# Loads of later weights moved into the latent attention's block, and the routing's broadcast reads split in two

## The chip, the cores and the metric

One Trainium2 chip, one core of it. The metric is the device time of one launch in microseconds (us), median over runs. The engines are TensorE (PE in the profile, its weight loads PEld), VectorE (DVE), ScalarE (ACT), GpSimd (POOL) and SyncE (SP, which here only issues DMAs).

## What is computed

Eight residual layers run over x, 32 sequences of 256 tokens with 128 channels, all in f32. Each layer sees a layer norm of x. The parts that matter here are the first, second and fourth layer:

```python
x = x + latent_attention(layernorm(x))       # 16 heads, 32 latent channels, causal softmax
x = x + moe(layernorm(x))                    # 8 experts, top 2, and a shared expert
x = x + linear_attention_small(layernorm(x))
x = x + moe(layernorm(x))                    # the same weights again
x = x + linear_attention_large(layernorm(x))
x = x + expert_choice_ffn(layernorm(x))
x = x + delta_rule_mixer(layernorm(x))
x = x + expert_choice_ffn(layernorm(x))

# in moe, for each token:
scores = softmax(xn @ gate_w.T)              # 8 experts
# keep the two largest, g[e] = score or 0
y = sum_e g[e] * (w2[e] @ (silu(w1[e] @ xn + b1[e]) * (w3[e] @ xn + b3[e])) + b2[e]) + shared(xn)
```

## The kernel before, in words

x stays in SBUF for the whole program as 64 tiles of 128 tokens. The program is a chain of stages. A stage (`Stage`) takes its buffers and semaphores, runs one block in which every engine has its own instruction list, and ends in `__exit__`: GpSimd clears each semaphore of the stage, one instruction each, and then comes a barrier of all engines (line 80). The next stage starts when the slowest engine, SP included, has come to that barrier.

The order at the start of the program is:

- Stage `load`: SP reads x in four parts of 1 MB, ACT reads the constants and the six weights of layer 1 (names `A_...`), DVE takes `bn_stats` of each tile as the parts land (line 2746).
- Stage `norm0` (`finish_stats`): seven short DVE instructions and one ACT square root turn the statistics into mean and 1/deviation (lines 186 to 195). In the same block SP runs `fetch_second`: the DMA issues of all the weights of layers 2 to 5 and 7 (names B, C, E, G), in line 2705. Nothing waits for them here. `wait_second` in stage `norm1`, after layer 1, does.
- Stage `latent` (`latent_attention`): layer 1. PE, ACT, DVE and POOL work in it, SP has nothing. Its first PE instructions multiply weights of layer 1 (line 284), its first DVE instructions are line 619.

The mixture-of-experts layers (`top2_ffn`, named `ffn_b` and `ffn_d`) have a gate stage, a softmax and top-2 stage on DVE, and then the main stage. There the signed routing weights are transposed to rows of experts (`gT`), written to DRAM (`route`, line 872) and read back once for each of 16 groups of 512 tokens, each time broadcast to all 128 partitions: `gB[n % 2]`, 128 x 8 x 512 f32, 2 MB written (line 879). All 16 reads stand in SP's list in order; read n is issued, from n = 2 on, once DVE has done the last `mask` of group n - 2. For each group DVE makes eight scaled inputs (`scale`, line 995), one for each expert, and eight masked factors (`mask`, line 1004). `scale(.., 0)` of the next group stands near the end of the current one. PE runs 28 matmuls of 512 columns and 12 sets of 128 columns for each group; its matmuls on `xs` wait for `scaled`. The lines that wait and start are:

```python
if e == 0:
    vec.wait_ge(gB_in[s].sem, gB_in[s].now(i))
ago(vec, h_ps, n, e - 1 if e >= 4 else e - 3)
vec.scalar_tensor_tensor(xs[:, e % 4, :], gB[s][:, e, :], 0.0, tokens(n), ALU.max, ALU.mult)
```

A group goes: `scale` 0 and 1 and the shared expert's two products (`front`), then `scale` 2 and 3, then for each expert e `mask` e + 1, `second` e (line 1010), `scale` e + 4 and the sum (line 1034).

Of the kernel before, what the change touches and what calls it, by code (L numbers as in the profile page):

```python
# [19 lines left out]
P = 128  # L20
# [128 lines left out]
def residual(sh, vec, c, i, y, done):  # L149


    x = sh.x[:, bass.ds(2 * i, 2), :]
    n = c.mark(vec.tensor_tensor(x, x, y, ALU.add))  # L153
    c.need(n)
    for k in range(2):
        ins = vec.bn_stats(sh.stats[:, bass.ds(2 * i + k, 1), :], sh.x[:, bass.ds(2 * i + k, 1), :])  # L156
    if done is not None:
        ins.then_inc(done.sem, 1)
# [11 lines left out]
def finish_stats(sh, name, on_sync=None):  # L170

    nc = sh.nc
    with Stage(nc, name) as st:
        ch = st.chain()
        var_ready, std_ready = st.semaphore("var_ready", 1), st.semaphore("std_ready", 1)
        dm, var = st.sb("dm", [P, sh.tiles]), st.sb("var", [P, sh.tiles])
        with nc.Block() as block:
            s, mean, rstd = sh.stats, sh.mean[:, 0:sh.tiles], sh.rstd[:, 0:sh.tiles]

            if on_sync:  # L180
                block.sync(on_sync)

            @block.vector
            def _(vec):
                c = Chain(vec, ch)
                vec.tensor_tensor(mean, s[:, :, 1], s[:, :, 4], ALU.add)
                vec.tensor_tensor(var[:], s[:, :, 2], s[:, :, 5], ALU.add)
                c.link(vec.tensor_tensor(dm[:], s[:, :, 1], s[:, :, 4], ALU.subtract))
                c.link(vec.tensor_tensor(dm[:], dm[:], dm[:], ALU.mult))
                c.link(vec.tensor_scalar(dm[:], dm[:], 0.25, LN_EPS, ALU.mult, ALU.add))  # L190
                vec.scalar_tensor_tensor(var[:], var[:], 1.0 / D, dm[:], ALU.mult, ALU.add).then_inc(var_ready.sem, 1)
                c.link(vec.tensor_scalar(mean, mean, 0.5, None, ALU.mult))

                vec.wait_ge(std_ready.sem, 1)
                vec.reciprocal(rstd, var[:])

            @block.scalar
            def _(act):

                act.wait_ge(var_ready.sem, 1)  # L200
                act.activation(var[:], var[:], ACT.Sqrt).then_inc(std_ready.sem, 1)


def latent_attention(sh, w):
# [10 lines left out]
    with Stage(nc, "latent") as st:  # L215
# [61 lines left out]
            return not isinstance(n, int) or n >= 0  # L277

        with nc.Block() as block:

            @block.tensor
            def _(pe):
# [505 lines left out]
def top2_ffn(sh, w, name):  # L788
# [6 lines left out]
    nc, NE, NS, SH = sh.nc, 8, sh.seqs, 2  # L795
    NI, N2, STEPS = NS // 2, 2 * T, NE + 2
    half = sh.tiles // 2
    TL = min(16, half)
    NB, rows = sh.tiles // TL, NE * TL
    with ExitStack() as ctx:  # L800
# [4 lines left out]
        route = nc.dram_tensor(f"{name}_route", [NB, NE, TL * P], F32, kind="Internal").ap()  # L805
# [29 lines left out]
        with Stage(nc, name) as st:  # L835
            touch, gT = st.sb("touch", [P, 1]), st.sb("gT", [rows, NB, P])
            gB = [st.sb(f"gB{s}", [P, NE, N2]) for s in range(2)]
# [3 lines left out]
            X, H, Z = ([st.ps(f"{n}{j}_ps", 512) for j in range(2)] for n in "xhz")  # L841
            ch = st.chain()
            ready, gT_ps, gT_sb = (st.semaphore(n, 1) for n in ("ready", "gT_ps", "gT_sb"))
            stored, gB_in = st.semaphore("stored", 16), [st.semaphore(f"gB{s}_in", 16) for s in range(2)]
            scaled, masked = st.semaphore("scaled", NE, True), st.semaphore("masked", NE, True)
            x_ps, h_ps, act_done = (st.semaphore(n, STEPS, True) for n in ("x_ps", "h_ps", "act_done"))
            t1_done, down, d_taken = (st.semaphore(n, NE, True) for n in ("t1_done", "down", "d_taken"))
# [3 lines left out]
            def ago(eng, sig, n, m):  # L851

                eng.wait_ge(sig.sem, sig.now(n, m) if m > 0 else sig.last(n, m + sig.per))
# [10 lines left out]
            def tokens(n):  # L864
                return xT_all[:, bass.ds(n * N2, N2)]

            with nc.Block() as block:

                @block.sync
                def _(sync):  # L870
                    sync.wait_ge(gT_sb.sem, 1)
                    sync.dma_start(route.rearrange("n e (t s) -> (e t) n s", s=P), gT[:]).then_inc(stored.sem, 16)
                    sync.wait_ge(stored.sem, 16)
                    for n in range(NI):
                        if n >= 2:
                            sync.wait_ge(masked.sem, masked.now(n - 2))
                        t = 4 * n
                        src = route[t // TL, :, t % TL * P:t % TL * P + N2]
                        sync.dma_start(gB[n % 2][:], src.unsqueeze(0).broadcast_to([P, NE, N2])).then_inc(gB_in[n % 2].sem, 16)

                @block.gpsimd
                def _(pool):
# [103 lines left out]
                @block.vector  # L986
                def _(vec):
                    c = Chain(vec, ch)

                    def scale(i, s, e):  # L990
                        n = 2 * i + s
                        if e == 0:
                            vec.wait_ge(gB_in[s].sem, gB_in[s].now(i))
                        ago(vec, h_ps, n, e - 1 if e >= 4 else e - 3)
                        vec.scalar_tensor_tensor(xs[:, e % 4, :], gB[s][:, e, :], 0.0, tokens(n), ALU.max, ALU.mult).then_inc(scaled.sem, 1)

                    def shared(n, k):
                        vec.wait_ge(act_done.sem, act_done.now(n, k + 1))
                        vec.wait_ge(x_ps.sem, x_ps.now(n, k + 1))
                        vec.tensor_tensor(hz[:, k, :], hz[:, k, :], X[k][:], ALU.mult).then_inc(hz_done.sem, 1)  # L1000

                    def mask(n, s, e):
                        vec.wait_ge(t1_done.sem, t1_done.now(n, e + 1))
                        vec.scalar_tensor_tensor(t1[:, e % 4, :], gB[s][:, e, :], 0.0, t1[:, e % 4, :], ALU.is_ge, ALU.mult).then_inc(masked.sem, 1)

                    def second(n, e):
                        vec.wait_ge(down.sem, down.now(n, e + 1))
                        vec.wait_ge(masked.sem, masked.now(n, e + 1))
                        dst = t1[:, e % 4, :] if e else ysum[:]
                        vec.scalar_tensor_tensor(dst, Z[e % 2][:], w["B_b2T"][:, e:e + 1], t1[:, e % 4, :], ALU.add, ALU.mult).then_inc(d_taken.sem, 1)  # L1010

                    def front(i, s):
                        for e in range(2):
                            scale(i, s, e)
                        for k in range(SH):
                            shared(2 * i + s, k)

                    def one(i, s, last=False):
                        n = 2 * i + s
                        c.restart()  # L1020
                        for e in range(2, 4):
                            scale(i, s, e)
                        mask(n, s, 0)
                        for e in range(NE):
                            if e + 1 < NE:
                                mask(n, s, e + 1)
                            second(n, e)
                            if e + 4 < NE:
                                scale(i, s, e + 4)
                            if e:  # L1030
                                vec.wait_ge(d_taken.sem, d_taken.now(n, e + 1))
                                if e > 1:
                                    c.need(m)
                                ins = vec.tensor_tensor(ysum[:], ysum[:], t1[:, e % 4, :], ALU.add)
                                if e < NE - 1:
                                    m = c.mark(ins)
                                else:
                                    ins.then_inc(total.sem, 1)
                        if not last:
                            front(i + s, 1 - s)  # L1040
                        vec.wait_ge(out_ps.sem, out_ps.now(n))
                        for q in range(2):
                            residual(sh, vec, c, 2 * n + q, Y[:, T * q:T * q + T].rearrange("p (a b) -> p a b", a=2), out_read if q else None)

                    front(0, 0)
                    iterations(vec, one)
# [804 lines left out]
def delta_rule_mixer(sh, w):  # L1851
# [22 lines left out]
    with Stage(nc, "delta") as st:  # L1874
# [87 lines left out]
        with nc.Block() as block:  # L1962
# [625 lines left out]


LAYERS = [latent_attention, top2_ffn_first, linear_attention_small, top2_ffn_second,  # L2590
          linear_attention_large, expert_choice_ffn_first, delta_rule_mixer, expert_choice_ffn_second]

# [79 lines left out]
def build(nc, x_in, const_in, weights_in, out):  # L2672
    sh = Shared()
    sh.nc, sh.seqs = nc, x_in.shape[0]
    sh.tiles = x_in.shape[0] * T // P
    with ExitStack() as ctx:
# [26 lines left out]
        def fetch_second(sync):  # L2703
            for k in second:
                sync.dma_start(w[k], weights_in[k]).then_inc(second_sb, 16)

        def wait_second(sync):
            sync.wait_ge(second_sb, 16 * len(second))

# [36 lines left out]
                            vec.bn_stats(sh.stats[:, t, :], sh.x[:, t, :])  # L2746

        for n, layer in enumerate(LAYERS):
            finish_stats(sh, f"norm{n}", {0: fetch_second, 1: wait_second, 4: fetch_late, 5: wait_late}.get(n))
            layer(sh, w)  # L2750
            if n == 4:
                until_large.close()

        with Stage(nc, "store") as st:
            stored = st.semaphore("stored", 16)
# [25 lines left out]
```

## Time and profile before

| | |
|---|---|
| median of 3 runs | 5498.88 us (5494.19 to 5499.66) |
| the profiled execution | 5494.24 us, span 5492.5 us |
| mean granted TensorE clock | 0.952 |
| PE busy | 4771.3 us, 87% of the span |
| DVE busy | 3351.3 us, 61% |
| ACT busy | 2030.0 us, 37% |
| POOL busy | 511.3 us, 9% |
| DMA packets | 72579, 111.06 MB |

Times within the span count from its start. Because stages follow each other behind barriers, a share of busy time over the whole span says little about one stage: each has to be read by itself.

### The profile page before, as it was taken

To read this page: it belongs to the slowest core of one execution; us is meant where nothing else is said; L and a number is where in the kernel's file an instruction comes from. 1 tells how busy PE (TensorE), PEld (TensorE's weight loads), DVE (VectorE), ACT (ScalarE), POOL (GpSimd) and SP (SyncE) were. 2 spreads that over 40 slices of the span, in tenths; PEclk is the share of its full clock that TensorE was granted. 3 is DMA by queue.
4 is the path that set the end of the run, shared out by engine and by line. 5 is a ranking of instruction groups with operands and counts; after the bars stand their busy time and mean duration, and the time that the engine had idled before them with its cause. 6 is when DMAs were issued, how large, how long until landed. Compare 5 with 4: busy or idle time off the path is not lost. (4 is left out here: it accounts for less than half of the span.)

```text
span 5492.5 us, 144028 instructions
## 1 busy us (share of the span) xinstructions
PE 4771.3 (87%) x57896; PEld 3195.2 (58%) x57960; DVE 3351.3 (61%) x6470; ACT 2030.0 (37%) x3674; POOL 511.3 (9%) x458
## 2 busy tenths in 40 slices
PE   5999959989959999999999969997787888866997
PEld 2555524546625558888888847774444444435776
DVE  4555568878868865555555554444666666665443
ACT  2444434446634444444444432221222222223222
POOL 2444400002200000000000000000111111110000
PEclk9999979999979999999999989998999998988999
DMA  2000013320024430000000000000000000000001
GB/s 79 0 0 0 0 48 76 78 44 0 0 48 80 81 69 0 0 0 0 0 0 0 0 1 0 0 0 19 20 20 20 20 20 20 20 11 1 0 0 31
DMA packets 72579, 111.06 MB, mean 20 GB/s; under 512 B 7280, under 2 KB 36176, under 8 KB 71888
## 3 DMA queue, kind: packets, MB, share of 16 engines
q1 hardware_dynamic: 71552, 105.63, 8.8%
q8 instruction: 273, 4.47, 0.3%
q10 hardware_dynamic: 720, 0.67, 0.0%
q14 instruction: 34, 0.28, 0.0%
HBM read 82.07 MB, written 4.72 MB: 16 GB/s over the span
## 5 line engine op out<-in xcount | busy, mean ns | idle before, releaser
L1547 DVE SCALAR_TENSOR_TENSOR large_f<-large_qk_ps,large_e 128x512 f32<-128x512 f32 x257 | 177.8, 692 | 437.5 <-ACT large_e L1507 437.5
L1394 PE MATMUL large_o_ps<-large_v,large_A 128*128 128x65 f32 x3072 | 395.6, 278 | 4.1
L1394 PEld LDWEIGHTS large_o_ps<-large_v,large_A 128*128 128x128 f32 x3072 | 362.1, 191 | 38.3 <-issue 10.8
L499 ACT ACTIVATE latent_probs<-latent_ring 128x1024 f32<-128x1024 f32 x192 | 186.1, 1021 | 222.0 <-PE latent_ring L386 222.0
L1558 DVE TENSOR_TENSOR large_A<-large_scores,large_mask 128x768 f32<-128x768 f32 x256 | 242.9, 949 | 7.3 <-PE large_scores L1394 7.3
L584 DVE TENSOR_REDUCE latent_part<-latent_ring 128x8 f32<-128x1024 f32 x132 | 154.9, 1215 | 148.8 <-PE latent_ring L362 148.8
L2018 PE MATMUL delta_wide_bank<-delta_xT,delta_wtap 128*128 128x512 f32 x408 | 218.7, 667 | 28.8 <-DVE delta_outs L2400 19.2
L1394 PE MATMUL large_scores<-large_f 64*128 64x256 f32 (+1 forms) x2048 | 238.2, 349 | 0.0
L1505 ACT ACTIVATE large_neg<-large_qk_ps 128x512 f32<-128x512 f32 x257 | 153.4, 597 | 217.6 <-PE large_qk_ps L1394 217.6
L1394 PEld LDWEIGHTS large_scores<-large_f 64*128 64x128 f32 x2048 | 181.3, 186 | 86.1 <-issue 74.3
L1516 ACT COPY large_yT<-large_yT_ps 128x256 f32<-128x256 f32 x256 | 95.3, 372 | 357.1 <-PE large_yT_ps L1455 357.1
L1724 PE MATMUL ffn_h_h_ps<-ffn_h_xin,weights_in_turn 128*128 128x128 f32 x1024 | 153.8, 296 | 27.3 <-DVE ffn_h_selp L1807 26.5
L542 POOL TENSOR_SCALAR_AFFINE_SELECT latent_probs<-latent_probs 128x1024 f32<-128x1024 f32 x128 | 142.3, 1136 | 346.2 <-ACT latent_probs L499 344.6
L1724 PE MATMUL ffn_f_h_ps<-ffn_f_xin,weights_in_turn 128*128 128x128 f32 x1024 | 149.2, 290 | 27.3 <-DVE ffn_f_selp L1807 26.5
L1507 ACT ACTIVATE large_e<-large_neg 128x512 f32<-128x512 f32 x257 | 161.8, 630 | 8.0
L1394 PE MATMUL large_qk_ps<-large_xT,large_wqp 128*128 128x256 f32 x514 | 156.5, 386 | 1.6 <-DVE large_f L1547 1.1
L1724 PEld LDWEIGHTS ffn_h_h_ps<-ffn_h_xin,weights_in_turn 128*128 128x128 f32 x1024 | 133.0, 203 | 41.4 <-issue 31.7
L408 PEld LDWEIGHTS latent_out_ps<-latent_probs,latent_v_pad 128*32 128x32 f32 x3072 | 95.8, 109 | 102.5 <-POOL latent_probs L542 76.1
L1823 DVE COPY ffn_h_selT<-ffn_h_selT_ps 128x256 f32<-128x256 f32 x128 | 54.4, 425 | 165.3 <-PE ffn_h_selT_ps L1730 160.2
L1823 DVE COPY ffn_f_selT<-ffn_f_selT_ps 128x256 f32<-128x256 f32 x128 | 54.4, 425 | 164.4 <-PE ffn_f_selT_ps L1730 158.1
L1394 PE MATMUL large_qk_ps<-large_xT,large_wkp 128*128 128x256 f32 x514 | 153.3, 380 | 0.0
L2018 PEld LDWEIGHTS delta_chain_bank<-delta_Q,delta_Vt 32*32 32x32 f32 x8192 | 85.0, 107 | 116.2 <-issue 114.9
(499 smaller groups left out, 11198.3 us busy)
## 6 DMA issues: line engine op xcount, KB each, us to landing
ffn_b_gB<-ffn_b_route SPq DMA_DIRECT2D x16, 2048.0 KB, 15.4
ffn_d_gB<-ffn_d_route SPq DMA_DIRECT2D x16, 2048.0 KB, 15.3
delta_prod<-delta_v_f SPq DMA_DIRECT2D x272, 70.0 KB
weights_in_turn<-F_w_dram SPq DMA_DIRECT2D x2, 2048.0 KB, 11.0
out_dram<-x SPq DMA_DIRECT2D x1, 4096.0 KB, 15.9
consts<-const_dram ACTq DMA_DIRECT2D x1, 514.5 KB, 3.8
weights_in_turn<-B_w1T_dram SPq DMA_DIRECT2D x1, 512.0 KB, 3.6
weights_in_turn<-B_w3T_dram SPq DMA_DIRECT2D x1, 512.0 KB, 4.3
```

Source lines behind the costliest of these rows:

```text
L408: ins = pe.matmul(O[32 * (g % 4):32 * (g % 4) + 32, at:at + 128], v_pad[s][:, tk, GROUPS * SLOT * t + SLOT * g:GROUPS * SLOT * t + SLOT * ...
L499: act.activation(probs[u][:, 8 * p:8 * p + 8, :], pair(T_SLOT[u][p]), ACT.Exp, scale=SCALE).then_inc(expd.sem, 1)
L542: pool.affine_select(at, at, [[0, 8], [1, P]], ALU.is_ge, 0.0, base=0, channel_multiplier=-1).then_inc(masked.sem, 1)
L584: ins = vec.tensor_reduce(out, pair(S_SLOT[u][p]).rearrange("p (j r) t -> p j r t", r=4), AX.X, ALU.max)
L1394: return pe.matmul(out, lhsT, rhs, start=start, stop=stop, **k)
L1505: act.activation(neg[:, p % 2, :], QK[:], ACT.Relu, scale=-1.0).then_inc(neg_ready.sem, 1)
L1507: act.activation(e[:, p % 2, :], neg[:, p % 2, :], ACT.Exp, scale=-1.0).then_inc(elu_in.sem, 1)
L1547: vec.scalar_tensor_tensor(f[:, p % 2, :], QK[:], 0.0, e[:, p % 2, :], ALU.max, ALU.add).then_inc(f_ready.sem, 1)
L1558: vec.tensor_tensor(A[:, p % 2].rearrange("p a (b t) -> p a b t", b=3), S[:, 1024 * (p % 2):1024 * (p % 2) + 1024].rearrange("p (a b t) -> ...
L1724: ins = pe.matmul(H[e % 2][:, P * m:P * m + P], w["F_w1"][:, w0:w0 + P], xin[:, :, e, :], start=True, stop=True)
L1823: vec.tensor_copy(selT[:, e % 3, :], TR[:, 0:T]).then_inc(turned_sb.sem, 1)
L2018: return pe.matmul(out, lhsT, rhs, start=start, stop=stop, skip_group_check=True)
```

## The change

It has two parts.

1. `fetch_second` is no longer given to `finish_stats` of `norm0`. It is hung on the block of the latent attention as SP's program there. The DMAs, their order and the wait for them in `norm1` are the same.
2. Each broadcast read of the routing becomes two, experts 0 to 3 and experts 4 to 7, each 1 MB with its own semaphore. DVE waits for the first ahead of `scale` of expert 0 and for the second ahead of `scale` of expert 4. Each of the two stages has two semaphores more, so 21 in place of 19.

The rest of the kernel, the delta mixer of layer 7 too, is untouched.

```diff
         with nc.Block() as block:
+            if sh.on_sync:
+                block.sync(sh.on_sync)
...
-            stored, gB_in = st.semaphore("stored", 16), [st.semaphore(f"gB{s}_in", 16) for s in range(2)]
+            stored, gB_in = st.semaphore("stored", 16), [[st.semaphore(f"gB{s}_in{q}", 16) for q in range(2)] for s in range(2)]
...
                         t = 4 * n
-                        src = route[t // TL, :, t % TL * P:t % TL * P + N2]
-                        sync.dma_start(gB[n % 2][:], src.unsqueeze(0).broadcast_to([P, NE, N2])).then_inc(gB_in[n % 2].sem, 16)
+                        for q in range(2):
+                            e = slice(NE // 2 * q, NE // 2 * q + NE // 2)
+                            src = route[t // TL, e, t % TL * P:t % TL * P + N2]
+                            sync.dma_start(gB[n % 2][:, e, :], src.unsqueeze(0).broadcast_to([P, NE // 2, N2])).then_inc(gB_in[n % 2][q].sem, 16)
...
                         n = 2 * i + s
-                        if e == 0:
-                            vec.wait_ge(gB_in[s].sem, gB_in[s].now(i))
+                        if e % (NE // 2) == 0:
+                            sig = gB_in[s][2 * e // NE]
+                            vec.wait_ge(sig.sem, sig.now(i))
...
+        sh.on_sync = fetch_second
+
...
-            finish_stats(sh, f"norm{n}", {0: fetch_second, 1: wait_second, 4: fetch_late, 5: wait_late}.get(n))
+            finish_stats(sh, f"norm{n}", {1: wait_second, 4: fetch_late, 5: wait_late}.get(n))
```

## Rows read from the trace of the kernel before

**Rows 1.** Busy time by stretch: length, each engine's busy us, PEclk, DMA share, GB/s.

```profile
27.00:42.00 15.00, 0.00 (x0) 0.00 (x0) 0.00 (x0) 0.00 (x0) 0.00 (x0) 1.00 1.02 312
784.00:1200.00 416.00, 416.00 (x1236) 206.55 (x1236) 360.63 (x605) 191.21 (x283) 0.00 (x0) 1.00 0.31 73
```

**Rows 2.** Timeline of norm0 and the latent stage's start: start, length, instruction, [idle before].

```profile
23.89 0.36 SPq L2705 DMA_DIRECT2D weights_in_turn<-B_gateT_dram  x1
...
25.71 0.55 DVE L195 RECIPROCAL rstd<-norm_var 128x64 f32<-128x64 f32 x1 [0.29 <-ACT norm_var L201]
...
40.72 0.43 SPq L2705 DMA_DIRECT2D G_wo<-G_wo_dram  x1
42.01 0.20 POOL L549 MEMSET latent_minus<- 128x128 f32 x1 [41.50 <-POOLq L80]
...
42.05 0.36 DVE L619 TENSOR_REDUCE latent_lane<-consts 128x1 f32<-128x4 f32 x4 [15.78 <-PEq L80]
```

**Rows 3.** The same timeline where stage norm1 ends.

```profile
700.69 0.55 DVE L195 RECIPROCAL rstd<-norm_var 128x64 f32<-128x64 f32 x1 [0.29 <-ACT norm_var L201]
702.12 0.12 POOL L668 MEMSET ffn_b_gate_wide<- 128x32 f32 x1 [6.53 <-POOLq L80]
```

**Rows 4.** Line 2746's DVE time, with x loading and after it: length, busy, PEclk, DMA share, GB/s.

```profile
8.60:19.00 10.40, 9.16 (x47) 1.00 1.03 284
19.50:23.20 3.70, 3.19 (x16) 1.00 0.00 0
```

**Rows 5.** DMA view from 45 to 120 us: GB/s in 40 slices, queue 8.

```profile
GB/s 0 0 0 0 0 0 0 0 0 0 0 0 0 0 0 0 0 0 13 0 0 4 0 0 0 0 0 9 0 0 0 0 9 0 0 0 0 0 0 9
...
q8 instruction: 4, 0.07, 0.4%
```

**Rows 6.** The read of the routing in ffn_b by tile: us from issue to landing.

```profile
DMA to landing us min/median/max: 14.9/15.4/27.4
```

**Rows 7.** Timeline of ffn_b's first group.

```profile
763.43 65.94 SPq L879 DMA_DIRECT2D ffn_b_gB<-ffn_b_route  x4
...
779.09 1.29 DVE L995 SCALAR_TENSOR_TENSOR ffn_b_xs<-ffn_b_gB,ffn_b_xT_all 128x512 f32<-128x512 f32 x2 [21.23 <-DMA ffn_b_gB<-ffn_b_route]
...
787.79 0.68 DVE L995 SCALAR_TENSOR_TENSOR ffn_b_xs<-ffn_b_gB,ffn_b_xT_all 128x512 f32<-128x512 f32 x1
...
806.61 1.28 DVE L995 SCALAR_TENSOR_TENSOR ffn_b_xs<-ffn_b_gB,ffn_b_xT_all 128x512 f32<-128x512 f32 x2
```

**Rows 8.** DMA view from 763 to 779 us, GB/s in 40 slices of 0.4 us.

```profile
GB/s 4 0 0 51 189 179 174 148 195 159 108 174 92 113 164 179 154 56 210 138 174 159 174 148 123 148 184 143 123 200 148 164 92 179 148 184 138 307 394 410
```

**Rows 9.** Timeline of ffn_d's first group.

```profile
1581.46 0.99 SPq L879 DMA_DIRECT2D ffn_d_gB<-ffn_d_route  x2
...
1596.65 1.29 DVE L995 SCALAR_TENSOR_TENSOR ffn_d_xs<-ffn_d_gB,ffn_d_xT_all 128x512 f32<-128x512 f32 x2 [20.43 <-DMA ffn_d_gB<-ffn_d_route]
```

**Rows 10.** Timeline of SP and DVE for ffn_b's third read.

```profile
802.29 0.36 SPq L879 DMA_DIRECT2D ffn_b_gB<-ffn_b_route  x1
...
833.33 1.28 DVE L995 SCALAR_TENSOR_TENSOR ffn_b_xs<-ffn_b_gB,ffn_b_xT_all 128x512 f32<-128x512 f32 x2
```

**Rows 11.** Busy time by stretch inside ffn_b's first wait: columns as in rows 1.

```profile
766.00:770.00 4.00, 0.00 (x0) 0.00 (x0) 0.00 (x0) 0.03 (x1) 0.00 (x0) 1.00 0.66 146
770.00:771.00 1.00, 0.00 (x0) 0.00 (x0) 0.00 (x0) 0.00 (x0) 0.00 (x0) 0.71 0.49 152
771.00:779.00 8.00, 0.00 (x0) 0.00 (x0) 0.00 (x0) 0.00 (x0) 0.00 (x0) 0.50 0.59 187
779.00:784.00 5.00, 2.96 (x4) 1.42 (x5) 3.74 (x7) 0.69 (x1) 0.00 (x0) 0.50 0.58 186
784.00:785.00 1.00, 1.00 (x3) 0.48 (x3) 0.65 (x1) 0.37 (x1) 0.00 (x0) 0.97 0.44 150
```

**Rows 12.** Timeline of DVE where the latent stage ends.

```profile
695.97 0.49 DVE L156 BATCH_NORM_STATS2 stats<-x 128x6 f32<-128x128 f32 x2
698.88 1.28 ACT L201 ACT_TABLE_LOAD   x1 [5.55 <-PEq L80]
```

## The prediction

> **What bounds the kernel now.** The program is a chain of stages behind barriers, so I read the busy time by stretch first, looking for stretches that the change touches and in which no engine works. There are three. The first is 27 to 42 us, where PE, DVE, ACT and POOL do nothing for 15.00 us while the DMA engines are full [rows 1]. The timeline says who is waited for [rows 2]: DVE's last instruction of norm0 ends at 25.71 + 0.55 = 26.26 us, but SP goes on issuing weight loads until 40.72 + 0.43 = 41.15 us (34 of them from 23.89 us on, 0.51 us apart), and the latent stage's POOL starts at 42.01. DVE's idle time ahead of line 619 is 15.78 us. Nobody needs the weights, only SP's arrival at the barrier.
>
> The second and third stretches stand at the head of the main stage of each mixture-of-experts layer. In ffn_b the first broadcast read is issued at 763.43 and `scale` of expert 0 starts at 779.09, with 21.23 us of idle DVE ahead of it [rows 7]; in ffn_d it is 1581.46 and 1596.65, with 20.43 us [rows 9]. That is 15.66 and 15.19 us of waiting for 2 MB of which the first `scale` needs an eighth. Further on in the stage PE is busy in all of the 416 us and DVE in 360.63 of them, 87% [rows 1]: there only work on PE's path would count.
>
> **Part 1, the loads moved.** It takes 34 issues out of norm0 and puts the same 34 into SP's empty list in the latent stage. norm0 then ends with DVE at 26.26 us. What the barrier and the clearing of norm0's three semaphores take shows in norm1, where SP has only a satisfied wait: from 700.69 + 0.55 = 701.24 to the next stage's POOL at 702.12, 0.88 us [rows 3]. So the latent stage starts at 26.26 + 0.88 = 27.14 in place of 42.01: 14.87 us less. The issues themselves then run from about 27.1 to 44.4 us and the data lands by about 48 us; their cover is the latent stage, which lasts until 696.46 us [rows 12], and their consumer's wait is behind it, in norm1. No other SP work is moved past them. If that cover were gone they would cost what they cost now.
>
> What is new is that the latent stage's first 20 us run beside full DMA engines. The nearest rows are `bn_stats` of x: 47 of them take 9.16 us with a DMA share of 1.03 and 16 take 3.19 us with a share of 0.00 [rows 4], 0.195 and 0.199 us each, so SBUF writes by DMA cost a DVE instruction nothing. Instruction fetch could meet the weights on the DMA engines, but the first fetch of queue 8 shows at about 79 us [rows 5], 37 us after the stage's start; in the new kernel that is about 64 us, 16 us after the last weight. I take 0 and keep 1 us as the other end.
>
> **Part 2, the read in halves.** What matters is when the first half has landed. Adding up the slices from 763 us [rows 8], the whole 2.10 MB have been moved by about 778.0, and `scale` starts 1.1 us later; half of it, 1.05 MB, by 771.3. With the same 1.1 us the first half is ready at 772.4, which is 6.7 us earlier. A second way: reads 1 and 2 are issued about 0.6 us apart and the first lands after 15.4 us, the second after 27.4 [rows 6], so 2 MB more take 12.6 us and 1 MB 6.3 us. I take 6.5 us for ffn_b and, since its wait is a little shorter, 6.4 for ffn_d: 12.9 us. The ends: at x's rate of 284 GB/s [rows 4] the second MB would take only 3.7 us and that would be all that is saved; at most it is half of 15.66, 7.8 us.
>
> Is something else late next? The second half lands when the whole did, at about 779.1 to 779.4. `scale` of expert 4 comes 8.70 us after that of expert 0 (787.79 after 779.09 [rows 7]), so at 772.6 + 8.7 = 781.3: covered by about 2 us, and what is saved can't pass 8.7 us. Read 2 lands at 764.0 + 27.4 = 791.4 and its first `scale` moves from 806.61 to 800.1: covered by 8.7 us. From read 3 on nothing waits: it is issued at 802.29, needed at 833.33 [rows 10], 31.0 us for 15.4. SP issues 16 more DMAs for each stage at 0.36 us and has nothing behind them.
>
> DVE executes one more wait for each group, 32 in all, for a semaphore that is long up. With DVE idle in 13% of the steady stretch [rows 1] I take 0; at 0.05 us each it would be 1.6 us. Two more semaphores for each stage are cleared at its end. From DVE's last instruction of the latent stage (696.46) to the next stage at 698.88 are 2.42 us with 27 semaphores [rows 12] against 0.88 with 3: 0.064 us each, 4 of them 0.26 us.
>
> The clock: PE stops at about 765.4 and its granted clock falls from 1.00 to 0.50 (2.4 to 1.2 GHz) between 770 and 771; it comes back at about 784, some 3 us after work does [rows 11]. PE would start again at about 774.5, still after the fall, so that restart costs the same as now, within 1 us either way for each stage.
>
> **Sum.** 14.87 + 6.5 + 6.4 - 0.26 = 27.5 us. From the profiled execution's 5494.24 us (its span is 5492.5) that is 5466.7. This execution was as fast as the fastest of the three runs and 4.6 us under their median of 5498.88; from the median it is 5471.4. I forecast 5470. The ends of the terms (13.9 to 14.9, twice 3.7 to 7.8, less 0.3 and up to 1.6) give 19.4 to 30.2 us less, so the likeliest case's own range is 5464 (30.2 from the profiled execution) to 5479 (19.4 from the median).
>
> Weighed against the Trainium skill: on rows 8 the read moves at some 145 GB/s. "DMA: Bandwidth & Descriptors", in "Rules for kernel authors", advises coalescing and at least 1 MiB per DMA, and its section "Anatomy of one DMA" gives a fit of 2.0 us and bytes over 436 GB/s (for DMAs issued from GpSimd). An estimate by that page has the whole at 6.8 us and a half at 4.4, so 2.4 us saved in each stage and 19.4 in all, 5475 from the profiled execution. The trace disagrees with the fit, at 15.4 us for the whole.
>
> **Rivals.** All times from the profiled execution; the median lies some 4.6 higher.
>
> A, the second MB is cheap: the read's slow rate belongs to its beginning, and the rest goes at x's 284 GB/s. For it: the rate rises to 307, 394 and 410 GB/s in the last slices [rows 8]; against it: these are slices in which the second read, of other addresses, has begun. Saved: 14.87 + 2 x 3.7 - 0.26 = 22.0, so 5472. Chance 0.07.
>
> B, the halves run together and land together, so the first `scale` waits as long as now. For it: both are in the queues within 0.5 us. Against it: today read 1 lands after 15.4 us with read 2 behind it, as long as the median of the reads that have nothing behind them, and read 2 after 27.4 [rows 6]. Then only part 1 is left: 14.87 - 0.26 = 14.6, so 5479.6. Chance 0.07.
>
> C, part 1 is partly given back: the latent stage's start, weight traffic beside it, runs slower, by late instruction or table loads. For it: a DMA share of 1.02 in 27 to 42 us [rows 1]. Against it: rows 4 and 5. If the 20 us beside the traffic took half as long again, 10 us would be lost: 27.5 - 10 = 17.5, so 5476.7. Chance 0.06. A page's rule bears on it. The same page of the Trainium skill says in "Queues, rings and completion order" that a DMA engine goes round its queues packet by packet, so a fetch would wait for some weight packets and not for all of them; no row here shows a fetch beside them.
>
> D, the slower side: a broadcast read costs by partitions written, not by bytes, so that each half takes as long as the whole, 15.4 us. For it: the read moves at half of x's rate, so bytes are not its only limit. Against it: nothing measured here splits it. The first `scale` would start as now, the second half would be 763.43 + 30.8 - 787.79 = 6.4 us late, and then 14 groups would need 30.8 us of reads in a period of 806.61 to 833.33, 26.7 us [rows 7, 10]: 4.1 us each, 57 us. Twice 64 less 14.6 is 113 us more, 5607. It decides from about 13.5 us for a half on (2 x 13.5 - 24.36 late at first and 14 x 0.3 later make 7 us for each stage, as much as part 1 gives). Chance 0.02.
>
> **How the numbers follow.** My forecast has 0.75, A 0.07, B 0.07, C 0.06, D 0.02, and 0.03 is for a shift of the whole program that no row shows. A measurement here can tell some 0.2%, 11 us, from no change. The forecast and A lie clear of that, B by 3.6 us and C by 6.5, so faster has 0.91 (all of the forecast and A, 0.09 of B and C); within 0.2% has 0.06 (the rest of B and C and part of the unexplained shift), slower 0.03. The range takes the forecast's own, A and most of C, and reaches 3 us below for runs as quick as the quickest: 5461 to 5481.
>
> **What the changed kernel's profile would show.** The latent stage's first instructions at about 27.1 us, the 34 SP issues of `fetch_second` beside them, and the stage as long as now (42.01 to 696.5, 654.5 us); a first broadcast read of 1 MB landing after about 9 us and 16 us for the second; DVE's wait ahead of the first `scale` 14.7 us in ffn_b and 14.0 in ffn_d; no wait of DVE for a DMA at expert 4 or in later groups; a stage of the same period of 26.7 us. I'd be wrong if the latent stage were longer than 655.5 us (C), if the first `scale` still came 15 us after the issue (B), or if SP's issues in the main stage drifted behind 26.7 us (D).

## The result and the profile after

| | before | after |
|---|---|---|
| median | 5499.82 us (6 runs, 5494.19 to 5512.19) | 5474.69 us (6 runs, 5471.23 to 5482.31) |
| ratio | | 0.9951, 95% interval 0.9940 to 0.9961 |
| profiled execution | 5494.24 us | 5471.23 us, span 5469.5 |
| PE busy, DVE busy | 4771.3, 3351.3 us | 4782.9, 3348.9 us |
| mean granted TensorE clock | 0.952 | 0.953 |

The kernel became faster by 25 us by the medians (27 by the ratio), 23.0 by the two profiled executions. The forecast was 5470 us, with 27.5 us to be gained. The interval of the ratio spans 21 to 33 us, so the total alone can't test a term of the sum; the stages have to.

Part 1. The timeline of norm0 and of the latent stage's start and end in the changed kernel, which answers to rows 2 and 3 (start, length, instruction, idle time before it):

```profile
25.52 0.55 DVE L195 RECIPROCAL rstd<-norm_var 128x64 f32<-128x64 f32 x1 [0.29 <-ACT norm_var L201]
26.78 0.36 SPq L2710 DMA_DIRECT2D weights_in_turn<-B_gateT_dram  x1
26.78 0.20 POOL L551 MEMSET latent_minus<- 128x128 f32 x1 [26.27 <-POOLq L80]
...
26.82 0.36 DVE L621 TENSOR_REDUCE latent_lane<-consts 128x1 f32<-128x4 f32 x4 [0.75 <-PEq L80]
...
43.56 0.80 SPq L2710 DMA_DIRECT2D G_wo<-G_wo_dram  x1
...
686.85 0.12 POOL L670 MEMSET ffn_b_gate_wide<- 128x32 f32 x1 [6.29 <-SPq L666]
```

DVE's idle time ahead of its first latent instruction is 0.75 us where it was 15.78 [rows 2]. The 34 issues now run beside the stage's work. The same 15 us by busy time, for rows 1's first line (length, busy time of PE, PEld, DVE, ACT, POOL, PEclk, DMA share, GB/s):

```profile
27.00:42.00 15.00, 7.81 (x23) 4.59 (x24) 2.26 (x7) 6.49 (x21) 5.25 (x23) 1.00 0.92 250
```

The DMA engines are nearly as full as before (share 0.92 and 250 GB/s, where it was 1.02 and 312), and every engine works. From its first POOL instruction to that of the next stage the latent stage and norm1 take 660.07 us; before it was 702.12 - 42.01 = 660.11 [rows 2, 3].

Part 2. The first group of ffn_b, for rows 7 (timeline), with the landing times of all 32 reads by tile, for rows 6:

```profile
748.29 35.16 SPq L883 DMA_DIRECT2D ffn_b_gB<-ffn_b_route  x6
...
757.95 1.29 DVE L1000 SCALAR_TENSOR_TENSOR ffn_b_xs<-ffn_b_gB,ffn_b_xT_all 128x512 f32<-128x512 f32 x2 [15.22 <-DMA ffn_b_gB<-ffn_b_route]
...
768.03 0.68 DVE L1000 SCALAR_TENSOR_TENSOR ffn_b_xs<-ffn_b_gB,ffn_b_xT_all 128x512 f32<-128x512 f32 x1
```

```profile
DMA to landing us min/median/max: 9.2/14.6/25.8
```

And that of ffn_d, for rows 9:

```profile
1561.35 3.16 SPq L883 DMA_DIRECT2D ffn_d_gB<-ffn_d_route  x4
...
1571.02 1.29 DVE L1000 SCALAR_TENSOR_TENSOR ffn_d_xs<-ffn_d_gB,ffn_d_xT_all 128x512 f32<-128x512 f32 x2 [14.91 <-DMA ffn_d_gB<-ffn_d_route]
```

The reader sees `scale` of expert 0 start 9.66 us after the first issue (15.66 before) and 9.67 us (15.19 before), and `scale` of expert 4 with no idle time put down to a DMA. But that second `scale` comes 10.08 us after the first one, where it came 8.70 us after it [rows 7]. The busy time by stretch shows at which clock PE worked (columns as above), for rows 11:

```profile
754.00:755.00 1.00, 0.00 (x0) 0.00 (x0) 0.00 (x0) 0.00 (x0) 0.00 (x0) 1.00 0.30 121
755.00:756.00 1.00, 0.00 (x0) 0.00 (x0) 0.00 (x0) 0.00 (x0) 0.00 (x0) 0.73 0.23 94
756.00:760.00 4.00, 0.10 (x1) 0.10 (x1) 2.05 (x4) 0.00 (x0) 0.00 (x0) 0.50 0.61 169
760.00:764.00 4.00, 4.00 (x5) 1.74 (x6) 2.34 (x4) 0.89 (x2) 0.00 (x0) 0.50 0.90 223
764.00:765.00 1.00, 1.00 (x2) 0.34 (x1) 0.00 (x0) 0.48 (x1) 0.00 (x0) 0.50 0.70 270
765.00:766.00 1.00, 1.00 (x3) 0.47 (x2) 0.00 (x0) 0.58 (x1) 0.00 (x0) 0.65 0.42 152
```

PE restarts at 759.9 and works at 1.2 GHz until about 765.7, 5.8 us; before, it restarted at 781.0 and was back at 2.4 GHz at 784.0, 3.0 us. In ffn_d the same stretch was 4.7 us before and is 5.1 now. It would be natural to blame the earlier restart for this; the kernels of the experiments show that it isn't the cause (section on why the prediction held).

Where the 23.0 us went, stretch by stretch, from the two traces:

| stretch | before | after | gained |
|---|---|---|---|
| load, to the table load of norm0 | 23.90 | 23.70 | 0.2 |
| norm0, to the latent stage's POOL | 18.11 | 3.08 | 15.0 |
| ffn_b: first issue to first `scale` | 15.66 | 9.66 | 6.0 |
| ffn_b: the rest, to the small attention | 436.3 | 437.9 | -1.5 |
| ffn_d: first issue to first `scale` | 15.19 | 9.67 | 5.5 |
| ffn_d: the rest, to the large attention | 437.2 | 437.5 | -0.4 |
| large attention's start to the store of the output | 3442.1 | 3444.3 | -2.2 |
| all else (latent stage, gates, small attention) | | | 0.4 |

### The profile page after: what moved, and what is told of

It reads as the page before. It is cut to its first block and busy times, and to the rows that moved or that the text cites. A ratio compares the mean times of both kernels' runs of the same rounds, so it can differ in the third digit from the quotient of the medians.

```text
span 5469.5 us, 144132 instructions
## 1 busy us (share of the span) xinstructions
PE 4782.9 (87%) x57960; PEld 3202.0 (59%) x57960; DVE 3348.9 (61%) x6470; ACT 2031.2 (37%) x3674; POOL 511.9 (9%) x458
## 5 line engine op out<-in xcount | busy, mean ns | idle before, releaser
L2023 PE MATMUL delta_wide_bank<-delta_xT,delta_wtap 128*128 128x512 f32 x408 | 214.2, 656 | 29.9 <-DVE delta_outs L2405 19.2
L1729 PEld LDWEIGHTS ffn_f_h_ps<-ffn_f_xin,weights_in_turn 128*128 128x128 f32 x1024 | 132.3, 202 | 41.4 <-issue 31.7
```

Source lines behind the costliest of these rows:

```text
L1729: ins = pe.matmul(H[e % 2][:, P * m:P * m + P], w["F_w1"][:, w0:w0 + P], xin[:, :, e, :], start=True, stop=True)
L2023: return pe.matmul(out, lhsT, rhs, start=start, stop=stop, skip_group_check=True)
```

## The experiments

Stage lengths from the profiles of all of them are in one table at the end of this section. Every ratio is against the kernel before, timed on the same chip. Diffs are cut at the dots.

**Part 1 alone.** The broadcast reads are whole again:

```diff
-                        for q in range(2):
-                            e = slice(NE // 2 * q, NE // 2 * q + NE // 2)
...
+                        sync.dma_start(gB[n % 2][:], src.unsqueeze(0).broadcast_to([P, NE, N2])).then_inc(gB_in[n % 2].sem, 16)
...
```

> The kernel before with the loads moved and the broadcast reads whole. My theory: all of part 1 is SP's arrival at the barrier of norm0, so the latent stage starts about 15.0 us earlier and the total falls by 14.6 to 15.2 us, ratio about 0.9973; the two first waits of DVE for the routing stay at 21.2 and 20.4 us. Rival (C of the prediction, traffic slows the latent stage): the stage from its first to the next stage's first instruction is longer than 656.9 us of the kernel before, and the total falls by under 12 us.

Median 5488.47 us, ratio 0.9973 (0.9960 to 0.9986), which is 14.9 us of 5501.84. The latent stage starts at 27.0 us and the two waits are 21.3 and 21.3 us. The interval is wide, 8 to 22 us; the start of the stage is what shows the 15. The latent stage and norm1 took 661.5 us, 1.3 more than before, but they took 661.6 in the run of part 2 alone too, where no weights are loaded beside them. So no loss to the traffic shows.

**Part 2 alone.** The loads are back in norm0:

```diff
-            finish_stats(sh, f"norm{n}", {1: wait_second, 4: fetch_late, 5: wait_late}.get(n))
+            finish_stats(sh, f"norm{n}", {0: fetch_second, 1: wait_second, 4: fetch_late, 5: wait_late}.get(n))
```

> The kernel before with the reads in halves and the loads where they were. My theory: the first scale comes 9.7 us after the first issue in both stages, 6.0 and 5.5 us sooner, and 1.0 to 2.5 us are given back at PE's restart at the half clock, so the total falls by 9 to 11 us, ratio about 0.998. Rival (the parts depend on each other, or the halves gain by something else than the first wait): the sum of this run's gain and that of part 1 alone misses the whole change's 25 us by more than 5.

Median 5488.87 us, ratio 0.9977 (0.9967 to 0.9986), 12.7 us, a little more than expected; the two main stages together are 11.1 us shorter than before. The sum of the two parts by their ratios, 27.5 us, is close to the whole change's 27. No effect of one part on the other shows, within intervals of several us.

**Both halves awaited at expert 0.**

```diff
-                        if e % (NE // 2) == 0:
-                            sig = gB_in[s][2 * e // NE]
-                            vec.wait_ge(sig.sem, sig.now(i))
+                        if e == 0:
+                            for sig in gB_in[s]:
+                                vec.wait_ge(sig.sem, sig.now(i))
```

> The changed kernel, but DVE waits for both halves ahead of expert 0. My theory: the whole gain of part 2 is that the first half is enough to start, so the first scale comes 15 to 15.7 us after the first issue as before, and the kernel is 9 to 12 us slower than the changed one. Rival (two DMAs in flight move the 2 MB faster than one): the first scale comes 14 us or less after the issue, and part of the gain stays.

Its timeline in ffn_b:

```profile
747.67 3.42 SPq L883 DMA_DIRECT2D ffn_b_gB<-ffn_b_route  x4
...
763.52 1.29 DVE L1000 SCALAR_TENSOR_TENSOR ffn_b_xs<-ffn_b_gB,ffn_b_xT_all 128x512 f32<-128x512 f32 x2 [21.40 <-DMA ffn_b_gB<-ffn_b_route]
```

15.85 us after the issue, 15.5 in ffn_d. Median 5483.28, ratio 0.9967 (0.9953 to 0.9981): 8.6 us over the changed kernel's median, a little less than the 9 to 12 expected; the interval overlaps that of part 1 alone. Splitting moves nothing faster; the second half lands when the whole did. Only the earlier start counts.

**Weights issued later in the latent stage.**

```diff
-            if sh.on_sync:
-                block.sync(sh.on_sync)
+            @block.sync
+            def _(sync):
+                sync.wait_ge(y_turned.sem, 1)
+                sh.on_sync(sync)
```

> The changed kernel, but SP issues the weights of later layers only once the latent stage is under way (after its first sequence's output is turned, some 65 us in), so that its start has no traffic beside it. My theory: weight traffic costs the start nothing, so the time from the stage's first instruction to its first maximum on DVE stays 19.2 us and the total stays within 1 us of the changed kernel's. Rival (traffic slows the start): the start shortens by 1 to 5 us and the total falls by as much.

The first weight is now issued at 86.55 us. Median 5472.26, ratio 0.9948 (0.9931 to 0.9964), the same as the changed kernel's. The first maximum of the latent stage in this kernel, and then in the changed one, by timeline of DVE:

```profile
46.16 1.22 DVE L588 TENSOR_REDUCE latent_mx<-latent_ring 128x8 f32<-128x1024 f32 x1 [10.43 <-PE latent_ring L366]
```

```profile
45.99 1.23 DVE L586 TENSOR_REDUCE latent_mx<-latent_ring 128x8 f32<-128x1024 f32 x1 [10.21 <-PE latent_ring L364]
```

Both stages began at 26.8 us. With no traffic beside it the start is not shorter (19.4 us against 19.2), and the stage with norm1 takes 660.2 us against 660.1: rival C is out.

**Quarters.** Four reads of two experts for each group, waits at experts 0, 2, 4 and 6:

```diff
-                        for q in range(2):
-                            e = slice(NE // 2 * q, NE // 2 * q + NE // 2)
+                        for q in range(4):
+                            e = slice(NE // 4 * q, NE // 4 * q + NE // 4)
...
```

> The changed kernel with the broadcast reads in quarters, two experts each, and DVE's waits at experts 0, 2, 4 and 6. My theory (landing time is a start of some 3 us plus bytes at 6.2 to 6.6 us for each MB, in the order of issue): the first quarter is there 6.3 to 6.8 us after the issue, the second about 9.7 us, and scale of expert 2, 2.4 us after that of expert 0, waits up to 1 us. Then 2 to 3 us less for each stage, 4 to 6 in all, ratio about 0.994 against the kernel before. Rival (a fixed cost for each DMA that the halves hid): the first quarter lands at 8 us or later and nothing is gained.

```profile
749.26 10.33 SPq L883 DMA_DIRECT2D ffn_b_gB<-ffn_b_route  x8
...
755.50 1.29 DVE L1000 SCALAR_TENSOR_TENSOR ffn_b_xs<-ffn_b_gB,ffn_b_xT_all 128x512 f32<-128x512 f32 x2 [11.80 <-DMA ffn_b_gB<-ffn_b_route]
759.50 1.29 DVE L1000 SCALAR_TENSOR_TENSOR ffn_b_xs<-ffn_b_gB,ffn_b_xT_all 128x512 f32<-128x512 f32 x2 [1.52 <-DMA ffn_b_gB<-ffn_b_route]
```

The first `scale` comes 6.24 us after the issue (5.56 in ffn_d), a little sooner than the 6.3 to 6.8 expected, and expert 2 then waits 1.52 us, more than the 1 expected. The two main stages are 8.2 us shorter than in the changed kernel's profile. Median 5467.75, ratio 0.9933 (0.9917 to 0.9950), whose interval overlaps the changed kernel's. From 6.24, 9.66 and 15.85 us for 0.5, 1 and 2 MB an estimate of this read's landing is a start of some 3 us and some 6 to 6.5 us for each MB, in the order of issue.

**Reading from distinct addresses.** The halves are read from x in DRAM in place of the routing, so DVE scales by other values and the output is not the layer's; first with the pieces of a partition behind one another (the first `x_flat` line), then 2 KB pieces apart (the second):

```diff
-                            src = route[t // TL, e, t % TL * P:t % TL * P + N2]
+                            src = sh.x_flat[:, e, :]
...
+    sh.x_flat = x_in.rearrange("s t d -> (s t d)").rearrange("(p e n) -> p e n", p=P, n=512)
+    sh.x_flat = x_in.rearrange("s t d -> (s t d)").rearrange("(e p n) -> p e n", p=P, n=512)
```

> The changed kernel, but each half is read from x in DRAM, other addresses for every partition, in place of the routing that all partitions read; same bytes, same 2 KB pieces, so DVE scales by other values. Theory that the broadcast source (all 16 DMA engines on the same few KB) is what holds the read at 145 GB/s: the first half lands about 5.5 us after the issue in place of 9.2 (1.05 MB at x's 284 GB/s and 1.8 us around it), first scale some 4 us earlier in each stage. Rival (the descriptors or the writes into SBUF limit it): 9 us as in the changed kernel.

The first `scale` came 4.7 us after the issue. But the DMA view showed fewer packets than 2 KB pieces would make, so two things had changed at once, and the expectation's "same 2 KB pieces" did not hold. The second run separates them:

> As the run that read x in place of the routing (DVE scales by other values), but with every 2 KB piece apart from the next, since there the four pieces of a partition lay behind one another in DRAM and were moved as one: its packets were larger as well as its addresses distinct, and its first scale came 4.7 us after the issue. Theory that the shared source of a broadcast is the limit: the first scale comes about 5 us after the issue here too, and the DMA engines move over 280 GB/s. Rival (2 KB pieces are the limit): 9 us or more and about 145 GB/s, as in the changed kernel.

The DMA view of 748 to 760 us, GB/s in 40 slices of 0.3 us, of this run and of the changed kernel, whose first reads are issued at 749.17 and 748.29:

```profile
GB/s 292 292 104 0 0 0 0 48 96 246 266 259 375 416 416 341 253 259 273 321 403 396 416 362 369 314 369 430 423 389 389 423 410 403 375 403 403 369 403 382
```

```profile
GB/s 0 0 0 0 96 184 191 177 150 177 191 130 191 171 157 48 109 177 157 102 7 177 184 143 137 0 123 205 157 164 184 143 212 150 177 184 123 109 55 335
```

The first `scale` is 5.74 us after the issue, and the same 2 KB pieces move at 318 GB/s from 751 to 754 us and 392 from 754 to 760, where the changed kernel's read moves at 149 (749.5 to 758 us). So neither the pieces' size nor the writing of them is the limit; the source is. That its limit is the sharing, all partitions reading the same few KB, is the likely reading and not fully shown: the source is also another tensor, an input in place of one written some 2 us before, and no run broadcast a part of x. The two kernels had medians of 5464.93 and 5471.16 us, ratios 0.9930 (0.9910 to 0.9950) and 0.9939 (0.9913 to 0.9964).

**PE kept at work in the first wait.**

```diff
                     pe.wait_ge(gT_sb.sem, 1)
+                    for _ in range(10):
+                        pe.matmul(Y[:], ident, xT_all[:, 0:N2], start=True, stop=True, skip_group_check=True)
                     iterations(pe, one)
```

> The changed kernel with ten more 512-column f32 matmuls on PE, into a PSUM bank that is overwritten later, in each stage's first wait. My theory (what part 2 gave back, 1.4 us in ffn_b and 0.6 in ffn_d, and more that both kernels lose, is PE's restart at 1.2 GHz): the granted clock stays at 1.00, the time from scale 0 to scale 4 of the first group falls from 10.1 and about 10.3 us to some 7 to 8.7, and the total by 2 to 6 us. Rival (the restart is bound by DVE and ACT): that time stays and the total too.

The total missed by far: 5554.74 us, ratio 1.0094 (1.0077 to 1.0110). In ffn_d the restart did what was expected (`scale` 0 to 4 in 7.21 us, 9.73 in the changed kernel), and the clock stayed up:

```profile
1563.00:1572.00 9.00, 9.00 (x22) 4.06 (x21) 0.00 (x0) 1.20 (x2) 0.00 (x0) 0.98 0.78 128
1572.00:1574.00 2.00, 1.68 (x4) 0.38 (x2) 1.17 (x2) 0.00 (x0) 0.00 (x0) 1.00 1.02 163
1574.00:1575.00 1.00, 0.22 (x1) 0.22 (x2) 1.00 (x3) 0.00 (x0) 0.00 (x0) 1.00 1.07 170
1575.00:1577.00 2.00, 2.00 (x5) 0.83 (x5) 1.78 (x4) 0.81 (x2) 0.00 (x0) 1.00 1.02 154
```

In ffn_b it fell to 0.50 at 761 to 762 us all the same, after a pause of 2.17 us without a matmul, and `scale` 4 came after 8.91 us. The loss came from elsewhere: the delta mixer, layer 7, with the same instructions, took 1292 us, 85 more. In ffn_b the pause is the one ahead of this line of PE:

```profile
760.87 1.83 PE L907 MATMUL ffn_b_x_ps<-ffn_b_xs,weights_in_turn 128*128 128x512 f32 x2 [2.17 <-DVE ffn_b_hz L1007]
```

PE's idle time in the mixer for which the profile shows no releaser ("issue"; total us, times, longest), in the changed kernel and then in this one:

```profile
PE delta_chain_bank L2023 <- issue: 79.1, 73, 2.8
PE delta_wide_bank L2023 <- issue: 16.8, 16, 1.7
PE delta_wide_bank L2030 <- issue: 13.4, 6, 2.5
PE delta_chain_banks L2023 <- issue: 9.2, 13, 1.8
```

```profile
PE delta_chain_bank L2025 <- issue: 133.8, 88, 2.8
PE delta_wide_bank L2032 <- issue: 31.5, 6, 5.7
PE delta_wide_bank L2025 <- issue: 7.3, 12, 1.7
PE delta_chain_banks L2025 <- issue: 2.3, 5, 0.9
```

That is 118.5 us and then 174.9, 56 us more; PE's busy time in the mixer also grew, from 945.1 to 969.6 us with the same number of matmuls. The mixer is the stage in which 249 of the changed kernel's 273 instruction packets are fetched. This kernel fetches 279.

**Quarters with eight of those matmuls.**

```diff
+                    for _ in range(8):
+                        pe.matmul(Y[:], ident, xT_all[:, 0:N2], start=True, stop=True, skip_group_check=True)
```

> Quarters and eight of the same matmuls together, as the candidate for a kernel faster than both. If both gains are there and add: 6 to 11 us under the changed kernel, ratio about 0.9935 against the kernel before. If either theory fails, only the other's share; if the matmuls, 0.85 us each, last longer than the shortened wait, up to 1 us is lost again in each stage.

Median 5554.95, ratio 1.0096 (1.0079 to 1.0113), where 6 to 11 us under the changed kernel were expected. The main stages are the shortest of all, 441.3 and 441.9 us, and the delta mixer takes 1298.

**Ten short matmuls at the end of each main stage.** They change neither the wait nor the clock there, only how many instructions lie ahead of the delta mixer:

```diff
                     iterations(pe, one)
+                    for _ in range(10):
+                        pe.matmul(X[0][:, 0:32], ident, xT_all[:, 0:32], start=True, stop=True, skip_group_check=True)
```

> The changed kernel with ten extra matmuls on PE (32 columns each, their result unused) at the end of each mixture-of-experts main stage, so as many more PE instructions ahead of the delta mixer as the ten of the earlier run had, but not in the first wait and some 1 us of work in each stage. Theory that the 85 us lost in the delta mixer came from where PE's instructions lie (248 instruction packets are fetched in that stage, PE waits for its own issue): the delta mixer takes some 1290 us in place of 1207 here too, total about 5555. Rival (the warm clock or the work in the wait did it): the delta mixer stays at 1205 to 1214 us and the total is 1 to 3 us over the changed kernel's.

Median 5561.5 of two runs (5549.81 and 5573.2), ratio 1.0113 (1.0079 to 1.0147). The busy time by stretch of the delta mixer in this kernel and, below it, in the changed one:

```profile
3718.00:5025.00 1307.00, 986.67 (x30050) 535.90 (x30050) 762.06 (x1146) 304.73 (x570) 155.58 (x50) 0.89 0.08 18
```

```profile
3717.00:4924.00 1207.00, 945.13 (x30050) 518.18 (x30050) 758.90 (x1148) 305.17 (x571) 155.64 (x50) 0.92 0.08 20
```

The same 30050 matmuls, 100 us more. The first wait and its clock are as in the changed kernel here, so the warm clock isn't the cause; what the three slow kernels share is 64 or 80 more PE instructions ahead of the mixer.

**Thirty-two matmuls of 128 columns in the first wait.**

```diff
+                    for _ in range(32):
+                        pe.matmul(Y[:, 0:128], ident, xT_all[:, 0:128], start=True, stop=True, skip_group_check=True)
```

> The changed kernel with thirty-two matmuls of 128 columns in each first wait in place of ten of 512: the same 8 us of PE work, another number of instructions (four for each f32 matmul, so 256 more in all, which is 16 KB if an instruction has 64 bytes, the mean size of the profile's instruction packets). If the loss goes by position and repeats with the packet's size, the delta mixer is back at 1205 to 1214 us and the total 2 to 5 us under the changed kernel's; if it goes by position in another way, any length from 1205 to 1300; if it is the warm clock, 1290 again.

Delta mixer 1210 us, PE's "issue" time there 80.2 us in `delta_chain_bank` against 79.1 in the changed kernel. Eighty more PE instructions cost 85 to 100 us, 256 more cost nothing, so it isn't their number. The slow kernels fetch 279 instruction packets each, this one 274, the changed kernel 273: 256 more instructions took one packet more, so the six more of the slow ones are not there for the added instructions themselves.

Median 5467.45, ratio 0.9937 (0.9916 to 0.9959), 7 us under the changed kernel's median where 2 to 5 were expected, with overlapping intervals. In ffn_d the clock stayed up and `scale` 0 to 4 took 7.22 us, although PE paused longer than in ffn_b of the run with ten:

```profile
1573.00:1575.00 2.00, 0.00 (x0) 0.00 (x0) 1.60 (x3) 0.00 (x0) 0.00 (x0) 1.00 0.99 157
1575.35 1.12 PE L907 MATMUL ffn_d_x_ps<-ffn_d_xs,weights_in_turn 128*128 128x512 f32 x2 [2.35 <-DVE ffn_d_hz L1007]
```

In ffn_b it fell again, and `scale` 0 to 4 took 8.91 us. The main stages are 446.7 and 444.6 us against 447.5 and 447.2, together 3.4 us less, but only 1.6 less than in the kernel with the weights later, whose main stages are those of the changed kernel. The total can't tell either.

**Quarters with thirty-two matmuls of 96 columns.**

```diff
+                    for _ in range(32):
+                        pe.matmul(Y[:, 0:96], ident, xT_all[:, 0:96], start=True, stop=True, skip_group_check=True)
```

> Quarters of the read and thirty-two matmuls of 96 columns in each first wait, as many PE instructions more as in the run before. Delta mixer as in that run. If it is at 1205 to 1214 us, the gains of quarters (5 to 8 us) and of the warm restart (2 to 5 us) add and the ratio against the kernel before is about 0.992; this is then the fastest of all.

Median 5460.53, ratio 0.9927 (0.9908 to 0.9945), the lowest of all; over quarters alone the stages gain 1.3 us together, so most of it is the quarters. Its interval overlaps that of quarters alone.

Stage lengths in us: each main stage from its first read's issue to the next layer's first DVE instruction, the delta mixer from its first tap matmul to the gate of the next layer:

| kernel | ffn_b | ffn_d | delta mixer |
|---|---|---|---|
| before | 452.0 | 452.3 | 1205 |
| after | 447.5 | 447.2 | 1207 |
| part 1 alone | 453.2 | 453.6 | 1211 |
| part 2 alone | 446.8 | 446.4 | 1209 |
| both halves at expert 0 | 452.9 | 452.8 | 1208 |
| weights later | 446.5 | 446.4 | 1205 |
| quarters | 443.5 | 443.0 | 1214 |
| distinct addresses | 441.3 | 442.2 | 1210 |
| distinct, 2 KB apart | 443.0 | 442.8 | 1214 |
| ten matmuls in the wait | 446.7 | 444.7 | 1292 |
| quarters, eight matmuls | 441.3 | 441.9 | 1298 |
| ten matmuls at the end | 446.9 | 447.8 | 1308 |
| thirty-two matmuls | 446.7 | 444.6 | 1210 |
| quarters, thirty-two | 442.9 | 442.4 | 1214 |

## Why the prediction held, and where it didn't

- Part 1, forecast 14.87 us: 15.03 in norm0, 14.9 by the run of part 1 alone. The barrier's 0.88 us was 0.71 (26.07 to 26.78). The cover held: the latent stage with norm1 is as long as before to 0.04 us in the two profiles (660 to 662 us over all the kernels), and with the traffic taken away from its start it is not faster. The 34 issues ran to 44.4 us, as forecast.
- First half of the read, forecast 6.5 and 6.4 us: 6.0 and 5.5. The mechanism is shown (waiting for both halves takes the gain back), the size was 0.5 and 0.9 us too large. The step that was off is the landing time read off the slices, 9.0 us; it was 9.66 and 9.67, and 9.6 to 10.1 in every other kernel with halves. By the changed kernel's DMA view above, 1.05 MB had moved by about 756.7 us, 8.4 us after the issue where the slices of before gave 7.9, and `scale` started 1.2 us later. The bounds 3.7 and 7.8 held it.
- The second half is covered: true, no wait of DVE at expert 4. It landed 15.85 us after the issue by the run that waits for it at expert 0, where 15.7 to 16.0 was forecast.
- The clock "costs the same as now, within 1 us": in this pair of profiles it missed in ffn_b, by a little. PE stayed at 1.2 GHz for 5.8 us where it was 3.0, and `scale` of expert 4 follows 1.4 us later; in ffn_d it was 5.1 where it was 4.7, and 0.2 us. Over all kernels the step holds, and the earlier restart is not the cause of the 5.8. With PE's first matmul at 766.75 us the kernel of part 1 alone, whose reads are whole, shows

```profile
766.00:772.00 6.00, 5.25 (x6) 2.17 (x7) 3.19 (x6) 1.37 (x2) 0.00 (x0) 0.50 0.49 158
```

and the changed kernel's own main stages show 3.3 us where only the weights are loaded later:

| kernel (ffn_b, ffn_d) | issue to first `scale` | PE at 1.2 GHz after the restart | `scale` 0 to 4 | first `scale` to the next layer |
|---|---|---|---|---|
| before | 15.66, 15.19 | 3.0, 4.7 | 8.70, 9.51 | 436.3, 437.2 |
| part 1 alone | 15.72, 16.03 | 5.3, 5.5 | 9.81, 9.90 | 437.5, 437.5 |
| both halves at expert 0 | 15.85, 15.51 | 4.2, 4.7 | 9.27, 9.52 | 437.1, 437.3 |
| after | 9.66, 9.67 | 5.8, 5.1 | 10.08, 9.73 | 437.9, 437.5 |
| part 2 alone | 9.66, 9.57 | 4.4, 3.8 | 9.38, 9.09 | 437.2, 436.9 |
| weights later | 9.90, 9.81 | 3.3, 3.3 | 8.82, 8.82 | 436.6, 436.6 |
| ten matmuls at the end | 10.05, 9.84 | 3.3, 5.4 | 8.81, 9.87 | 436.9, 438.0 |

- The means say it best: to the first `scale` 15.66 us in the three kernels that wait for the whole and 9.77 in the four that wait for a half, from there to the next layer 437.1 and 437.2, PE at 1.2 GHz after the restart for 4.5 and 4.3. So part 2 is worth 5.9 us for each stage, 11.8 in all, and nothing is given back; the two terms that the prediction put at nothing or near it, the 32 more waits and the cleared semaphores, don't show either. The forecast was 12.9 - 0.26 = 12.6. The pair of profiles alone gives 9.6 (904.3 to 894.7) because the restarts of before were among the short ones and those of after among the long ones.
- The sum from the profiled execution, 5466.7, was 4.5 us under the measured 5471.23: 3.0 are part 2's in this pair, and 2.2 lie behind the large attention's start, in stages that the change doesn't touch. Those wander: the delta mixer alone takes 1205 to 1214 us over eleven kernels in which it is the same. That the 27 us by the ratio are within 1 of the forecast's 27.5 is in part luck, as its interval is 12 us wide.
- Rival A (the second MB is cheap) is out: both halves at expert 0 land after 15.85 us and the first after 9.66, so the second takes 6.2 us for 1 MB. B is out by the first `scale` at 9.66 us. C is out by the run with the weights later. D is out: a quarter lands after 6.2 us, a half after 9.7, a whole after 15.7, so the read costs by bytes.
- The Trainium skill's fit ("DMA: Bandwidth & Descriptors", section "Anatomy of one DMA"), from which an estimate has half the read save 2.4 us, is far from this read's 6.0. The fit is for DMAs issued from GpSimd, and these are SyncE's. With distinct addresses the read came nearer to it, 5.74 us from the issue to the first `scale` where an estimate by the page's fit gives 4.4 for the first MB.

## What to carry to other kernels

DMA issues are work of the engine that issues them: 34 of them are 17 us, and a barrier waits for them though nobody waits for the data. Put them in the block of a stage that is long enough. Where a wait stands ahead of work that needs only the first part of a read, split the read in the order of need, and price it as a fixed time, some 3 us here, and the bytes at the rate that this very access has. Before a difference of a us or two between two profiles gets a cause, look at how much the same stretch differs between kernels in which it is the same. After any edit look also at the stages you didn't touch: in three of the kernels here they cost 85 to 100 us, where the change gained 25.

## What the runs showed of the hardware that was not expected

- A broadcast read from DRAM, the same few KB for all 128 partitions, moved at about 150 GB/s; the same number of 2 KB pieces from distinct addresses, in another tensor, moved at 318 to 392 GB/s.
- Eighty more PE instructions (ten f32 matmuls, four instructions each, in two stages) far ahead of the delta mixer made it 85 to 100 us longer with the same 30050 matmuls; with 64 more it was 91 us longer, with 256 more as long as ever. The slow kernels fetch 279 instruction packets of some 16 KB, the others 273 or 274. This agrees with a rule by the instructions' position in the packets but doesn't prove it; what in the position matters wasn't tried, and the cause stays open.
- The granted clock fell to 0.50 after 2.17 us without a matmul in one place (ffn_b with ten matmuls in the wait) and stayed up through pauses of 1.10 us (ffn_d of the same run) and 2.35 us (ffn_d with thirty-two), so the length of the pause alone doesn't decide it.
- After a restart PE stayed at 1.2 GHz for 3.0 to 5.8 us in fourteen restarts of the same code, with means of 4.5 us in the kernels that wait for the whole read and 4.3 in those that wait for a half.
